# Local attention: the third transpose of a head's probabilities on 64 partitions instead of 128

### Which function is being tuned?

```python
def local_attention(q, k, v):                      # WINDOW = 64, blocks of 64 queries
    bq = q.reshape(b, h, w, WINDOW, d) * QK_SCALE
    bk, bv = (look_around(bk), look_around(bv))    # the block before and the own block
    sim = jnp.einsum('bhwid,bhwjd->bhwij', bq, bk)
    mask = (i < j) | (i > j + WINDOW) | (j == -1)
    attn = jax.nn.softmax(jnp.where(mask, -max, sim), axis=-1)
    out = jnp.einsum('bhwij,bhwjd->bhwid', attn, bv)

def _layer(x, ...):
    h = shift_token(x)
    ... q, k, v, l2norm, rotary_xpos, local_attention ...
    x = x + o @ wo
    ... layernorm(shift_token(x)), a * gelu(g) ...
    return x + h @ w2 + b2
```

### What was edited?

The third transpose of each of the 64 heads (8 periods of 8 heads) reads 64 partitions of the probabilities instead of 128, takes a 64 by 64 corner of the identity, and writes 64 columns of PSUM instead of 128. The other two, the copies and the matmuls that read them stay as they are.

```diff
 pe.wait_ge(s_["p"], count(s, 16, 2 * h + 1))
 j = h % 4
-for dst, src in ((0, 256), (128, 0), (256, 128)):
-    last = nc.tensor.transpose(quad[:, j, dst:dst + 128], w["p"][:, j, src:src + 128], ident[:])
+for dst, src, n in ((0, 256, 128), (128, 0, 128), (256, 128, 64)):
+    last = nc.tensor.transpose(quad[:, j, dst:dst + n], w["p"][0:n, j, src:src + 128], ident[0:n, 0:n])
 last.then_inc(s_["tr_mm"], 1)
```

### What did one profiled run look like?

How to read it: one execution, slowest core, us unless ns; L and a number is a source line. 1 busy time by engine, 2 the same in 40 slices (tenths; PEclk the granted TensorE clock), 3 DMA queues, 4 the chain that set the end, 5 groups by cost and what they waited for, 6 DMA issues and landing times.

```text
span 354.2 us, 7922 instructions; the slowest of 8 cores (346.5 to 354.2 us)
## 1 busy us (share of the span) xinstructions
PE 286.3 (81%) x2960; PEld 221.1 (62%) x2960; DVE 220.6 (62%) x521; ACT 217.1 (61%) x487; POOL 144.1 (41%) x205
## 2 busy tenths in 40 slices
PE   2255488798897878669899999999999989988844
PEld 1143366566575645547778778878778778776733
DVE  0423657496668543625495798968957858686413
ACT  2125256568767763246579787786795867866542
POOL 5640405325226684642055656443552543430000
PEclk9998969699899996757999999999999999999978
DMA  6183120211100031043002002020020020110001
GB/s 134 43 215 114 43 73 22 56 31 41 52 17 0 3 81 68 0 96 98 2 3 61 2 3 62 0 62 2 2 61 0 7 58 2 40 38 2 16 0 31
DMA packets 14870, 14.51 MB, mean 41 GB/s; under 512 B 3008, under 2 KB 12784, under 8 KB 14832
## 3 DMA queue, kind: packets, MB, share of 16 engines
q1 hardware_dynamic: 14832, 14.01, 15.8%
HBM read 5.61 MB, written 0.52 MB: 17 GB/s over the span
## 4 chain that ended last, share of the span: by engine, by line
issue 30%; PE 26%; POOL 18%; ACT 8%; DVE 8%; DMA 5%; SPq 4%; POOLq 0%; ACTq 0%; DVEq 0%
POOL b_heads L905 7%; POOL b_heads L919 5%; ACT stacks L748 4%; PE bank L493 2%; DMA stacks<-parts 2%; PE quad L452 2%; DMA a_k_ones<-a_k_ones_dram 2%; DMA b_rep<-b_rn 2%; ACT probs L736 2%; PE quad L441 2%; PE quad L1092 1%; PE quad L457 1%; PE quad L1102 1%; POOL b_hT_lo L912 1%; PE bank L1196 1%
## 5 line engine op out<-in xcount | busy, mean ns | idle before, releaser
L905 POOL TENSOR_TENSOR b_heads<-b_rot_c,b_rot_s 128x256 f32<-128x256 f32 x64 | 45.5, 733 | 55.8 <-DVE b_rot_s L1326 55.6
L583 DVE TENSOR_REDUCE a_row_max<-quad 128x1 f32<-128x128 f32 (+1 forms) x128 | 38.6, 350 | 33.7 <-PE quad L444 33.1
L1473 ACT ACTIVATE b_p<-quad,b_neg_max 128x128 f32<-128x128 f32 (+1 forms) x128 | 39.0, 409 | 15.8 <-DVE b_neg_max L1302 15.8
L325 POOL TENSOR_SCALAR_AFFINE_SELECT probs<-probs 128x256 f32<-128x256 f32 x64 | 25.7, 426 | 43.9 <-ACT probs L736 43.8
L441 PE MATMUL quad<-a_mask_q,identb 128*128 128x256 bf16 x64 | 20.3, 317 | 25.7 <-ACT stacks L748 12.6
L736 ACT ACTIVATE probs<-quad 128x768 f32<-128x768 f32 x32 | 25.9, 809 | 17.4 <-PE quad L457 17.3
L919 POOL TENSOR_TENSOR b_heads<-b_heads,b_rep 128x512 f32<-128x512 f32 x16 | 26.5, 1669 | 23.7 <-DMA b_rep<-b_rn 23.5
L748 ACT ACTIVATE stacks<-stacks 32x256 fp32r<-32x256 f32 x64 | 26.5, 415 | 12.2 <-DMA stacks<-parts 10.8
L1102 PE MATMUL quad<-ident,b_p 128*128 128x128 f32 x192 | 29.7, 287 | 3.8 <-ACT b_p L1473 3.4
L1297 DVE TENSOR_REDUCE b_row_max<-quad 128x4 f32<-128x512 f32 (+1 forms) x32 | 24.8, 817 | 9.3 <-PE quad L1092 9.2
L1102 PEld LDWEIGHTS quad<-ident,b_p 128*128 128x128 f32 x192 | 22.6, 145 | 12.3 <-ACT b_p L1473 10.4
(11 more groups left out here) (172 smaller groups left out, 762.2 us busy)
## 6 DMA issues: line engine op xcount, KB each, us to landing
b_rep<-b_rn SPq DMA_DIRECT2D x32, 128.0 KB, 2.7
stacks<-parts SPq DMA_DIRECT2D x48, 64.0 KB, 2.2
early<-c_w_dram SPq DMA_DIRECT2D x2, 342.0 KB, 3.5
xa<-L_attn_x_dram SPq DMA_DIRECT2D x4, 128.0 KB, 2.9
stacks<-a_zeros SPq DMA_DIRECT2D x16, 32.0 KB, 2.0
b_sq_all<-b_w_qk_dram SPq DMA_DIRECT2D x1, 512.0 KB, 5.6
b_w_o_all<-b_w_o_dram SPq DMA_DIRECT2D x2, 256.0 KB, 6.7
b_rope<-b_rope_dram SPq DMA_DIRECT2D x1, 512.0 KB, 7.0
```

The source lines that it names most:

```text
L325: nc.gpsimd.affine_select(out=diag, in_=diag, pattern=[[0, 2], [1, 128]], compare_op=ALU.is_ge, fill=0.0, base=0, channel_multiplier=-1).t ...
L583: nc.vector.tensor_reduce(row_maxs[par][:, i, h:h + 1], bank_s[h % 2][:, cols], AX.X, ALU.max).then_inc(max_set, 1)
L905: nc.gpsimd.tensor_tensor(w["heads"][s % 2][u][:, half, :], w["rot_c"][u % 2][:, half, :], w["rot_s"][u % 2][:, 1 - half, :], ALU.add).the ...
L1473: nc.scalar.activation(w["p"][:, h % 4, at:at + n], quad[:, h % 4, cols], ACT.Exp, bias=w["neg_max"][:, i, h:h + 1]).then_inc(s_["p"], 1)
```

### What were the times without the change?

| | us |
|---|---|
| time, median of 3 runs | 356.85 (356.47 to 357.69) |
| the profiled execution: its own time | 357.7 |
| its span on the slowest core | 354.2 |
| TensorE busy with matmuls | 286.3 (81%) |
| TensorE weight loads (beside the matmuls) | 221.1 (62%) |
| VectorE busy | 220.6 (62%) |
| ScalarE busy | 217.1 (61%) |
| GpSimd busy | 144.1 (41%) |

### What did the forecast say?

The prediction took TensorE to bound the local layers: 64 heads at a net 0.146 us make 9.3 us, 55% of it 5.1 us, hence 361.9 us, shaded to 361.0 us, with a range of 354.5 to 364.5 us.

### Did it help?

Slower: a run takes 1.9% more time than it did.

The changed kernel takes 364.23 us (median), against 356.66 us for the kernel before in the same comparisons: 1.0193 times the time, 95% interval 1.0148 to 1.0238, so about 6.9 us slower.

What follows compares the result with a forecast made beforehand.

Steps and rivals of the forecast that it cites:

- TensorE bounds the local layers: In the local layers TensorE is nearly never free, at 9 or 8 tenths; all 192 transposes had only 3.8 us idle before them.
- Half the columns save 54 ns a head: Each head's third transpose streams 64 columns instead of 128, saving perhaps half of 108 ns: 3.5 us at most over 64 heads.
- A change of shape costs 0.10 us: Each head's 64-partition transpose, if it changes the array shape, pays about 0.10 us in and out: net 0.146 us, times 64 9.3 us.
- 55% of it reaches the end: Of the 9.3 us added on TensorE, 55% lands on the path, 5.1 us, since waits often follow a pair's last transpose.
- The way to the other side: 64 rows cost no change of shape and 60% of the 3.5 us saving reaches the end: 354.8 us; faster given 0.32.

### Why was the prediction right, and which of its terms was too small?

**Cause.** The change made the kernel 6.9 us slower (1.0193 times) because each 64-partition transpose makes TensorE change the shape of its array twice, from 128 partitions to 64 and back, and at each change the next weight load can't run ahead. Two heads' transposes took 1.08 us instead of 0.65, although they streamed 128 columns fewer. Four runs bear it out. With 72 partitions and columns instead of 64 the two heads took 0.57 us and the kernel 0.9976 times the time before (0.9941 to 1.0011). With the two 64-partition pieces of neighbouring heads side by side, the same instructions with half the changes, they took 0.85 us, and the ratio fell to 1.0074 (1.0037 to 1.0110, against 1.0148 to 1.0238 for the change). With 64 columns from all 128 partitions there was no step of 0.2 us and the load ran ahead. With 64 partitions and all 128 columns the steps were there, and the ratio was 1.0628.

**"TensorE bounds the local layers": right.** It is at 9 tenths in almost all slices there in both kernels, and the chain that ended last went from 26% to 50% TensorE. Before the change it was

```profile
issue 30%; PE 26%; POOL 18%; ACT 8%; DVE 8%; DMA 5%; SPq 4%; POOLq 0%; ACTq 0%; DVEq 0%
```

GpSimd's (POOL's) 18% of the old chain shrank to 2% while its busy time stayed (144.1 and 143.4 us). That fits pieces of GpSimd that had stood close to the end and that the longer TensorE work passed; no run tested it.

**"Half the columns save 54 ns a head": right without a change of shape, but worth little.** With 72 columns, worth 47 ns by the same rate, two heads saved 0.08 us of the 0.65, about 40 ns a head. Of 64 heads that makes 2.6 us, and about 0.9 us of it appeared in the time, with an interval that includes none. Half of the 0.08 us was already lost right behind the pair: up to the end of the two projection passes that follow, the kernel before took 249.46 + 0.60 - 248.81 = 1.25 us and the one with 72 columns 246.90 + 0.64 - 246.33 = 1.21. In the changed kernel the saving didn't appear at all, as the next matmul starts 0.20 us after the 64-column one.

**"A change of shape costs 0.10 us": the right kind of reading, too small in its sum.** It was read where 32-partition and 32-column matmuls follow full ones, as a delay of the first matmul of the new shape, and that much held: on the way in the start came 0.20 to 0.21 us after the one ahead, where full transposes start 0.108 us apart. The Trainium skill, "TensorEngine Tiling (Array Packing)", Key Properties, says that a change of the tiling mode drains the engine. The trace agrees: at both changes the next load starts with its matmul, 0.20 to 0.21 us after the matmul ahead, instead of 0.10 us before it. What the prediction left out is that the first weight load after a change isn't hidden. It starts together with its matmul, and the matmul behind comes about 0.05 us late: 0.16 us instead of 0.108 behind a full transpose, and 0.20 behind a 64-column one, of which 0.10 is the wait for the change, 0.05 the stream and 0.05 that load. So a change costs about 0.15 us (an estimate from these intervals), and a head 2 x 0.15 - 0.054 = 0.25 us, where the prediction had 2 x 0.10 - 0.054 = 0.146. Of the 0.25, (1.08 - 0.65) / 2 = 0.215 us a head lies between the first transpose and the matmul behind the pair; the last unhidden load falls behind that. By this price two changes for two heads should make 0.65 + 2 x 0.15 - 2 x 0.054 = 0.84 us, and with the short transposes side by side it was 0.85. The way out isn't a fixed 0.20 us: with two 64-partition transposes side by side the second one has its load hidden, and the way out behind it took 0.15 us.

**"55% of it reaches the end": nearly right.** 64 x 0.215 = 13.8 us, and 6.9 us is half of that. The timelines show where the other half went. A period has four such pairs of heads. From the first transpose to the matmul behind the pair, in one period of each kernel:

| pair of the period | before | after | difference |
|---|---|---|---|
| first, followed by a projection that waits | 248.00 - 246.95 = 1.05 | 251.68 - 250.59 = 1.09 | +0.04 |
| second | 249.46 - 248.81 = 0.65 | 253.57 - 252.49 = 1.08 | +0.43 |
| third | 257.09 - 255.82 = 1.27 | 261.19 - 260.02 = 1.17 | -0.10 |
| fourth | 258.44 - 257.87 = 0.57 | 263.05 - 261.97 = 1.08 | +0.51 |

The rows of the first, third and fourth pair before, and of the first, third and fourth after (timeline; brackets give the idle time ahead and what ended it):

```profile
246.95 0.84 PE L1102 MATMUL quad<-ident,b_p 128*128 128x128 f32 x6
248.00 0.39 PE L1025 MATMUL bank<-b_hT_hi,stacks 128*128 128x256 f32 x1 [0.21 <-DVE b_rot_s L1326]
255.82 1.12 PE L1102 MATMUL quad<-ident,b_p 128*128 128x128 f32 x6
256.39 0.31 PEld L1102 LDWEIGHTS quad<-ident,b_p 128*128 128x128 f32 x3 [0.26 <-ACT b_p L1473]
257.09 0.48 PE L1052 MATMUL bank<-stacks,b_hT_hi 128*128 128x512 f32 x1
257.87 0.82 PE L1102 MATMUL quad<-ident,b_p 128*128 128x128 f32 x6
258.44 0.48 PE L1052 MATMUL bank<-stacks,b_hT_hi 128*128 128x512 f32 x1
```

```profile
250.59 1.16 PE L1102 MATMUL quad<-ident,b_p 128*128 128x128 f32 x6
251.68 0.38 PE L1025 MATMUL bank<-b_hT_hi,stacks 128*128 128x256 f32 x1
260.02 1.21 PE L1102 MATMUL quad<-ident,b_p 128*128 128x128 f32 x6 [0.21 <-ACT b_p L1473]
261.19 0.48 PE L1052 MATMUL bank<-stacks,b_hT_hi 128*128 128x512 f32 x1
261.97 1.15 PE L1102 MATMUL quad<-ident,b_p 128*128 128x128 f32 x6
263.05 0.50 PE L1052 MATMUL bank<-stacks,b_hT_hi 128*128 128x512 f32 x1
```

Before, TensorE waited behind the first pair for a rotation on VectorE (0.21 us), and inside the third for the second head's exponentials (the load at 256.39); the steps filled this time. Inside the second and fourth nothing was waited for, and the step stands there in full. The four differences sum to 0.88 us; times 8 periods this is 7.0 us, against 6.9 measured. That match to a tenth is partly luck, for one period was read, and beyond the first matmul behind a pair there are changes that partly cancel:

```profile
250.25 0.22 PE L1083 MATMUL quad<-b_mask_q,identb 128*128 128x128 bf16 x1 [0.18 <-ACT probs L1482]
254.26 0.22 PE L1083 MATMUL quad<-b_mask_q,identb 128*128 128x128 bf16 x1
```

Behind the second pair the two projection passes end 0.53 us later instead of 0.43 (249.46 + 0.60 and 253.57 + 0.70, from the pairs' first starts), but the wait of 0.18 us ahead of the mask matmuls is gone (the first row is from the kernel before, the second from the changed one). Up to these the second pair made 250.25 - 248.81 = 1.44 into 254.26 - 252.49 = 1.77 us, 0.33 more. The third pair of the changed kernel, in turn, starts behind a wait of 0.21 us for the exponentials (the row at 260.02). The length of the periods is the firmer number: the five between the output projections at about 170 and 292 us took 119.4 us before and 123.5 us after (medians of the cores), 0.83 us a period, or 6.6 us for eight.

**The forecast time.** The terms gave +5.1 us, which was then shaded to +4.1 us for a likeliest time of 361.0 us, because the 0.10 us came from other shapes. The measured +6.9 us lies inside the stated range (up to 364.5 us) and the direction was given 0.55. The shading went the wrong way; with the measured 0.215 us a head the same 55% would have given +7.6 us. That the forecast was only 2.8 us short in the time owes something to luck, as a cost per head that was too small met a share that was slightly too large.

**The way to the other side**, no change of shape at 64 partitions and 354.8 us: that is what 72 partitions are, at 355.74 us, and what 64 are not.

### What carries over to other kernels?

Before a matmul on the critical engine is cut to fewer partitions, ask whether it leaves the array shape of its neighbours: here 72 of 128 partitions cost nothing extra, and 64 cost 0.215 us a head net. If the smaller shape is wanted, put the matmuls of that shape side by side, since it is mostly the changes that are paid (four for two heads took 1.08 us, two took 0.85), though that still cost more than no change at all (0.65). And count for each change the wait and also the first weight load behind it, which nothing hides. And price a step by what stands behind it: where the engine waits next anyway, it is free, where it streams on, it is paid in full.

### What did the runs show of the hardware?

- A change of shape cost two things. The next load and matmul waited until about 0.10 us beyond the stream ahead (0.20 us from start to start behind 128 columns), and then that load, started together with its matmul, kept the matmul behind it about 0.05 us late (0.16 us instead of 0.108 between f32 transposes). So the matmul behind a lone 64-column transpose came after 0.20 us as well, and behind the second of two side by side after 0.15.
- 72 partitions are still the full shape: six transposes took 0.57 us, against 0.65 with 128 partitions throughout and 1.08 with 64.
- An ordinary f32 matmul is two passes of load and matmul and an f32 transpose is one: replacing 64 transposes by ordinary matmuls with half the columns, on all 128 partitions, put the kernel at 1.0101 times its time. The second pass of 64 columns came 0.06 us after the first, and the matmul behind it 0.11 us later. On 64 partitions with 128 columns the second pass came 0.21 us after the first.
